# Attention and feed forward on eight cores: the chain of a projection split in three parts in the feed forward

## The edit

`after_project` is split. On VectorE, `projected` ends with the second layer norm's shift, `scaled` is the maximum and its scales, `rounded` the subtraction that ends the rounding. `projected(t+2)` stays at the end of round t; `scaled` comes in the next round after evictions 0 and 1, `rounded` after evictions 2 and 3. The output of tile t-2 moves back: its sums from after eviction 1 to after eviction 3, its shift from after eviction 3 to after eviction 5, its last operation from after eviction 5 to after eviction 7. ScalarE is put in the matching order, and SyncE issues the transpose of `xq` before the next loads and the transposes of `hq`.

```diff
@@ VectorE
-                def after_project(t):
+                def projected(t):
...
                     shift(k, d_n2)
+                def scaled(t):
+                    q = t % 2
                     eng.wait_ge(a_xn, t + 1)
                     eng.reduce_max(out=hx[:, q, 0:1], in_=xn2[:], axis=AX,
                                    apply_absolute_value=True).then_inc(dve, c.up())
                     scales(hx[:, q, :], d_xk, wsc[:, 0:1])
+                def rounded(t):
                     eng.wait_ge(a_xq, t + 1)
                     eng.tensor_single_scalar(out=xq(t), in_=xq(t), scalar=-MAGIC,
                                              op=ALU.add).then_inc(d_xq, 1)
+                def after_project(t):
+                    projected(t)
+                    scaled(t)
+                    rounded(t)
...
                         after_up(t, 0)
                         after_up(t, 1)
-                    if t >= 2:
-                        k = down_sum(t - 2)
+                    if 1 <= t < NT - 1:
+                        scaled(t + 1)
                     if t < NT:
                         after_up(t, 2)
                         after_up(t, 3)
+                    if 1 <= t < NT - 1:
+                        rounded(t + 1)
                     if t >= 2:
-                        shift(k, d_n3)
+                        k = down_sum(t - 2)
                     if t < NT:
                         after_up(t, 4)
                         after_up(t, 5)
                     if t >= 2:
-                        down_out(t - 2, k)
+                        shift(k, d_n3)
                     if t < NT:
                         biggest(t, 0)
                         after_up(t, 6)
                         after_up(t, 7)
+                    if t >= 2:
+                        down_out(t - 2, k)
+                    if t < NT:
                         biggest(t, 1)
...
                         if t + 2 < NT:
-                            after_project(t + 2)
+                            projected(t + 2)
@@ ScalarE, round t (the functions hold what stood in line before)
+                    if t < NT:
+                        gelu(t, 0)
+                        gelu(t, 1)
+                    if 1 <= t < NT - 1:
+                        rounded(t + 1)
+                    if t < NT:
+                        for hg in range(2, 6):
+                            gelu(t, hg)
                     if t >= 2:
+                        output(t - 2)
                     if t < NT:
+                        gelu(t, 6)
+                        gelu(t, 7)
+                    if t >= 2:
+                        store_y(t - 2)
...
                         if t + 2 < NT:
-                            after_project(t + 2)
+                            projected(t + 2)
@@ SyncE
                 for t in range(NT):
+                    if 1 <= t < NT - 1:
+                        turn_x(t + 1)
                     if t + 3 < NT:
                         load_row(t + 3)
...
-                    if t + 2 < NT:
-                        turn_x(t + 2)
```

More of the change, by code:

```diff
@@ L1209, in _, with projected @@
                 final(1, 1)
-                def after_project(t):
+                def projected(t):
                     q = t % 2
-                    n1 = K1[t]
-                    n2 = K2[t]
                     eng.wait_ge(s_xr[q], 16 * (t // 2 + 1))
@@ L1217, in after_project @@
                     eng.activation(out=xr[:, q, :], in_=xr[:, q, :], func=AF.Identity,
-                                   bias=rv[:, n1 % 4, 2:3]).then_inc(a_xr, 1)
+                                   bias=rv[:, K1[t] % 4, 2:3]).then_inc(a_xr, 1)
+                    n2 = K2[t]
                     eng.wait_ge(d_n2, t + 1)
@@ L1233, in after_project, with gelu, output, store_y @@
                                    scale=hx[:, q, 1:2], bias=c1536[:]).then_inc(a_xq, 1)
-                after_project(0)
+                def gelu(t, hg):
+                    eng.wait_ge(d_h, 8 * t + hg + 1)
+                    part = hb[t % 2][:, hg * 512:hg * 512 + 512]
+                    eng.activation(out=part, in_=part, func=AF.Gelu).then_inc(a_h, 1)
+                def output(u):
+                    eng.wait_ge(d_n3, u + 1)
+                    eng.activation(out=x2(u), in_=x2(u), func=AF.Identity,
+                                   bias=rv[:, K3[u] % 4, 2:3]).then_inc(a_x3, 1)
+                def store_y(u):
+                    eng.wait_ge(d_y, u + 1)
+                    eng.dma_start(out=y_out[u * P:(u + 1) * P, :],
+                                  in_=osb[:]).then_inc(s_y, 16)
+                projected(0)
+                rounded(0)
                 final(2, 1)
-                after_project(1)
+                projected(1)
+                rounded(1)
                 final(3, 1)
@@ L1240, in _ @@
                     if t < NT:
[L1241 to L1244, removed]
-                    if t >= 2:
[L1246 to L1253, removed]
-                    if t < NT:
[L1255 to L1263, removed]
+                        gelu(t, 0)
[5 more added lines that the diff above has]
+                            gelu(t, hg)
+                    if t >= 2:
+                        output(t - 2)
+                    if t < NT:
+                        gelu(t, 6)
[3 more added lines that the diff above has]
+                    if t < NT:
                         eng.wait_ge(d_hk, t + 1)
```

## The computation

```python
x = x + layernorm(attention(layernorm(x), Wq, bq, Wk, bk, Wv, bv))
x = x + layernorm(ffn(layernorm(x), W1, b1, W2, b2))

def bitlinear(x, W, b):      # ternary weights, 8-bit activations
    w_scale = clip(mean(abs(W)), EPS, None)
    Wq = clip(round(W / w_scale), -1, 1) * w_scale
    x_scale = clip(max(abs(x), axis=-1, keepdims=True), EPS, None)
    xq = clip(round(x * (127 / x_scale)), -128, 127) * (x_scale / 127)
    return einsum('bnd,hd->bnh', xq, Wq) + b

def ffn(x, W1, b1, W2, b2):  # 1024 -> 4096 -> 1024
    return bitlinear(gelu(bitlinear(x, W1, b1)), W2, b2)
```

## The kernel as it stood

| | |
|---|---|
| time, median of 3 | 2802.18 us (2799.44 to 2804.99) |
| profiled execution, its time | 2821.5 us |
| its span (slowest core, core 7) | 2819.9 us; cores 2773.5 to 2819.9 |
| PE busy | 2460.7 us (87%) |
| DVE busy | 1659.7 us (59%) |
| ACT busy | 1153.1 us (41%) |
| issue of the first and the last transpose of `xqt` from `zn` (14 of them) | 2268.6 and 2743.1 us |

### One profiled run, no edit

The page is one execution under the profiler, slowest core; times in us unless marked ns, Lnnn a source line. Parts: engine busy times, 40 slices in busy tenths (PEclk is TensorE's granted clock), DMA queues, the critical chain, the costliest instruction groups (busy, mean ns, idle before and its releaser), DMA issues.

```text
span 2819.9 us, 38963 instructions; the slowest of 8 cores (2773.5 to 2819.9 us)
## 1 busy us (share of the span) xinstructions
PE 2460.7 (87%) x10468; PEld 1048.5 (37%) x10468; DVE 1659.7 (59%) x3507; ACT 1153.1 (41%) x2194; POOL 666.9 (24%) x647
## 2 busy tenths in 40 slices
PE   4599999999999997789989989989996678988898
PEld 2244443334343443333333333333442233333333
DVE  5446666666666655344566666665453566666665
ACT  2445555555555555454322222333332333333332
POOL 1323333333333332223222222222320000000000
PEclk9799999999999998887888888888898899999999
DMA  6727777877777789886666676675457532333322
GB/s 188 200 75 187 187 184 177 182 184 187 185 185 183 175 200 232 209 197 164 155 159 153 163 178 155 179 165 107 103 107 129 164 66 67 74 75 68 75 53 60
DMA packets 731815, 418.38 MB, mean 148 GB/s; under 512 B 651728, under 2 KB 651728, under 8 KB 727120
## 3 DMA queue, kind: packets, MB, share of 16 engines
q1 hardware_dynamic: 672640, 272.72, 46.1%
q10 hardware_dynamic: 57168, 138.44, 15.3%
q0 software_dynamic: 1792, 4.73, 0.8%
HBM read 201.86 MB, written 56.62 MB: 92 GB/s over the span
## 4 chain that ended last, share of the span: by engine, by line
PE 36%; DVE 19%; ACT 17%; issue 15%; DMA 6%; ACTq 4%; DVEq 1%; POOL 1%; SPq 1%; POOLq 0%
PE bank L477 16%; PE bank L492 15%; DMA pt<-pbuf 5%; ACT vr L1074 5%; ACT pbuf L1127 3%; DVE s L900 2%; DVE cm L881 2%; ACT hq L1269 2%; ACTq L1085 2%; PE bank L555 2%; DVE mh L752 2%; PE bank L566 1%; ACTq L1079 1%; DVE hh L972 1%; DVE sc L833 1%
## 5 line engine op out<-in xcount | busy, mean ns | idle before, releaser
L492 PE MATMUL bank<-vr,pt 128*128 128x512 f16 x4096 | 1040.8, 400 | 70.2 <-DMA pt<-pbuf 70.0
L492 PEld LDWEIGHTS bank<-vr,pt 128*128 128x128 f16 x4096 | 415.2, 102 | 614.1 <-issue 284.4
L477 PE MATMUL bank<-kb,qs 128*128 128x512 f16 x2048 | 573.6, 406 | 72.7 <-ACT bank L1172 67.5
L736 DVE SCALAR_TENSOR_TENSOR z<-z,al,bank 128x512 f32<-128x512 f32 x480 | 356.1, 745 | 335.9 <-PE bank L492 330.1
L1127 ACT ACTIVATE pbuf<-bank,nb,kcol 128x512 f16<-128x512 f32 x256 | 198.8, 776 | 753.8 <-DVE nb L757 753.8
L477 PE MATMUL bank<-tb,qs 128*128 128x512 f16 x1536 | 428.0, 404 | 52.5 <-DVE cm L847 52.5
L365 POOL TENSOR_TENSOR tb<-kb 128x512 f16<-128x512 f16 x128 | 149.8, 1170 | 1200.4 <-DMA kb<-vr 1179.1
L477 PEld LDWEIGHTS bank<-kb,qs 128*128 128x128 f16 x2048 | 204.8, 103 | 368.7 <-issue 221.7
L555 PE MATMUL bank<-w1a,xqt 128*128 128x512 fp8e4 x896 | 235.4, 407 | 80.0 <-DVE h L965 67.8
L477 PEld LDWEIGHTS bank<-tb,qs 128*128 128x128 f16 x1536 | 153.9, 103 | 273.3 <-issue 166.0
L1194 ACT COPY sc<-bank 128x512 f32<-128x512 f32 x128 | 74.9, 585 | 375.6 <-PE bank L477 266.3
(11 more groups left out here) (135 smaller groups left out, 2286.9 us busy)
## 6 DMA issues: line engine op xcount, KB each, us to landing
xb<-x_in ACTq DMA_DIRECT2D x108, 512.0 KB, 4.8
xn_scr<-vr ACTq DMA_DIRECT2D x128, 256.0 KB, 2.6
vr<-xn_scr ACTq DMA_DIRECT2D x128, 256.0 KB, 3.4
wstream<-w1t SPq DMA_DIRECT2D x32, 1024.0 KB, 7.0
wstream<-w2t SPq DMA_DIRECT2D x32, 1024.0 KB, 7.0
xb<-x_in SPq DMA_DIRECT2D x20, 512.0 KB, 5.1
w_scr<-wo SPq DMA_DIRECT2D x32, 256.0 KB, 7.3
xr<-x_in SPq DMA_DIRECT2D x16, 512.0 KB, 4.5
```

The lines of the kernel that those rows point to most:

```text
L477: mm = eng.matmul(out[:], qs[:, p, slot, i, :], src(i), start=(first and i == 0), stop=(i == 3), skip_group_check=True)
L492: mm = eng.matmul(ZB[b][:], pt[:, a, s % 2, kt, :], vt(kap, kt // 4)[:, half * 512:half * 512 + 512], start=(kt == 0), stop=(kt == 7))
L736: eng.scalar_tensor_tensor(out=dst, in0=dst, scalar=al[:, a, s % 2:s % 2 + 1], in1=ZB[b][:], op0=ALU.mult, op1=ALU.add).then_inc(d_z, 1)
```

## Measured

Run time went down by 2.4%.

The changed kernel took 2738.42 us (median of four runs: 2731.91, 2736.71, 2740.13 and 2787.67), the kernel before 2803.59 us; the ratio is 0.9764, with a 95% interval of 0.9741 to 0.9787: 65 us faster. In some executions of either kernel (that of 2787.67 us here, and many on the chip of the experiments) the cores of one half of the chip were granted a lower clock and took longer, so what follows compares the feed forward of cores that kept theirs, not whole times.

What follows compares the result with a forecast made beforehand. VectorE's serial round was taken to bound each feed-forward tile: 3.6 us saved in each of 13 full tiles, 47 us, plus some 2 us in the first, 2802 - 49 = 2753 us, stated as 2754 us, range 2744 to 2771.

Steps and rivals of the forecast that it cites:

- That VectorE and not TensorE set the period: Feed forward, 16 token tiles: VectorE's own serial round sets the 36.5 us period; TensorE needs less, 31.9 us.
- The forecast's 31.9 us for TensorE: TensorE's need per feed-forward tile: 146 matmuls at the 0.219 us of the down product.
- the waits of 1.55, 1.55 and 0.82 us would be filled: VectorE's waits before row maximum, rounding and second maximum: evictions and output fill them, saving 1.4, 1.4 and 0.8 us.
- No new wait: Rounded tile transposed a whole tile ahead, banks 7 and 0 read well before the next projection: no new wait seen.
- the sum of what is saved: Feed forward: 3.6 us in each of 13 full tiles, 47 us, plus some 2 us in the first: 49 us.
- some 2 us in the first tile: First feed-forward tile: some 2 us saved, added to the 47 us of the 13 full tiles.
- The first term: One full feed-forward tile: VectorE's round falls from 36.5 to 32.9 us, saving 3.6 us.
- perhaps a little less: VectorE's wait before the output, in the 32.9 us round: expected to shrink perhaps a little, with no size given.
- The second term: Outside twelve full rounds: 3.6 us for a thirteenth full tile, some 2 us for the first, last two tiles unchanged.
- The way to end slower: Feed forward: busier TensorE is granted 0.8 of its clock, 39.9 us a tile, 2850 us; slower overall given 0.03.

## Review

### Why the forecast had the cause right and the size too small

A round is the time from VectorE's first eviction of one tile of `up` to its first of the next. The twelve rounds 2 to 13 are full, with an output and a projection in each; round 1 has no output yet, and from round 14 on there is no projection.

The main cause of the 65 us: before, VectorE's serial round set the period of each tile (36.7 us in the full rounds), with 52.0 us of waits for ScalarE in the twelve full rounds at four places; the change put evictions and the output into those waits, 4.5 us of them are left, and the twelve rounds became 49.2 us shorter, the whole feed forward 61.7 us.

**That VectorE and not TensorE set the period: right.** In the kernel before two full rounds took 36.52 us each though TensorE's granted clock was 1.00 in one and 0.95 in the other, and with only the output moved two neighbouring rounds took 35.04 us each, again at 1.00 and 0.95. With 2.28 us of VectorE's work added to the changed kernel a round grew by 2.1 us; with 2.2 us taken away it fell only by 1.1 us to 31.5, where TensorE was busy all the time. The forecast's 31.9 us for TensorE was 0.4 too high, and harmless.

**That the waits of 1.55, 1.55 and 0.82 us would be filled: right.** They measured 0.20, 0.19 and 0 us. "No new wait" held but for one of 0.98 us, VectorE's for TensorE at the start of round 2.

**The step that failed is the sum of what is saved, 47 us for thirteen full tiles and "some 2 us in the first tile", too small in two of its terms by about the same amount.** Either error alone would have left the time inside the range (2747 us by the sum); both together give 2740 us, below its end of 2744.

**The first term: 3.6 us for one full round, too small by 0.5 us, 6.0 us in twelve.** It left the wait before the output's last operation at its old size, "perhaps a little less". That wait was 0.48 us, ended by ScalarE's shift of the residual, and it went whole: 1.35 + 1.36 + 0.82 + 0.48 = 4.0 us, against 4.1 us measured in the mean of the full rounds; the tenth left over is of the size of the 0.09 us by which VectorE's operations overlap where they don't wait. With only the output moved a full round fell from 36.52 to 35.04 us, which is 0.82 + 0.48 and twice 0.09; with only the chain split the wait before the output fell to 0.14 us.

**The second term: everything around the twelve full rounds.** It gave 12.5 us, where the forecast had 5.6: 3.6 us for the thirteenth tile that it counted as full, 2 for the first tile, for which it gave no working, and nothing at the end. That is 6.9 us too few:

- Before round 1, 5.8 us. Maximum, scales and rounding of the coming tile stood ahead of the round's first eviction, and now stand behind it. Round 0 is rid of them (35.0 us before, 29.3 after), and round 14 has them in its place. There they cost nothing: with no projection left TensorE sets the time of round 14, busy 23.25 of its 23.83 us. Every kernel with the split has this gain (56.5 to 57.2 us up to round 1 on all cores), and the one with the moved output alone doesn't (62.6 to 63.2).
- Round 1, 5.4 us. It has no output in it, and VectorE waited there also for TensorE, which it had held up: 1.83 and 0.97 us before two evictions. These are now filled together with the two waits of 1.55 us. The lines of the kernel before:

```profile
2272.92 0.75 DVE L965 SCALAR_TENSOR_TENSOR h<-bank,hx,b1b 128x512 f32<-128x512 f32 x1 [1.83 <-PE bank L555]
2274.65 0.75 DVE L965 SCALAR_TENSOR_TENSOR h<-bank,hx,b1b 128x512 f32<-128x512 f32 x1 [0.97 <-PE bank L555]
```

- Round 14 to the end, 1.3 us. Here the clock does count: the last stall before was 2.15 us, and the eight matmuls of the group behind it took 3.4 us instead of 1.7; with 0.52 us of stall all ran at full pace. That this is the clock's doing shows within one execution: with only the output moved this stretch took 77.1 to 77.2 us on four cores, and 75.4 on the four whose matmuls all ran at full pace there.

```profile
2743.75 3.14 PE L555 MATMUL bank<-w1a,xqt 128*128 128x512 fp8e4 x7 [2.15 <-DVE h L965]
2663.81 1.67 PE L555 MATMUL bank<-w1a,xqt 128*128 128x512 fp8e4 x7 [0.52 <-DVE h L978]
```

The first line is of the kernel before, the second of the changed one.

**The way to end slower, that a busier TensorE is granted 0.8 of the clock and a tile takes 39.9 us: not seen in the changed kernel's profiled execution, and not excluded in general.** On its slowest core the clock of rounds 1 to 13 rose from 0.96 to 1.00. But with 2.2 us of VectorE's work taken away two cores of eight went down to a granted clock of 0.81 and 38.3 us a round, while the other six, with TensorE as busy, stayed at 1.00. What picks the cores is not shown; on such a core TensorE sets the time and the gain of this change would largely be gone (an estimate: the 38.3 us that its matmuls then take are more than the 36.7 us a round of the kernel before, so both kernels would be held at it).

With the terms put right (49.2 + 5.8 + 5.4 + 1.3 = 61.7 us) the forecast would have been 2802 - 62 = 2740 us. Of the measured 65 us, 3.5 lie in the attention, which the change doesn't touch, and stay open. The range reached only 10 us below the likeliest time, as if only the clock could be wrong, and not the count at the ends.

### What to carry to other kernels

Where two engines work in turns and one of them hardly idles, find whose serial round, its waits included, is as long as the period: every wait in it that independent work can fill is worth its own length, and a stall of the other engine may be moved or made longer at no cost as long as that engine keeps some idle time in the round. Do the sum for each wait of that round, small ones too, and then by itself for the first and the last rounds: a piece moved behind the pair of operations that the other engine waits for is gained once at the start, and paid back at the end only if the same engine still sets the time there. When the period is within a few per cent of the other engine's busy time (32.4 against 31.6 us here), further gains in this chain are worth only that difference: VectorE still waits some 80 us in the twelve full rounds (44.0 us for ScalarE before the roundings of `hq`, 19.4 for GpSimd, 17.0 for ScalarE before the residual), but filling all of it would give no more than the 13 us that lie between 32.6 and 31.5 us a round.

### What the hardware showed that was not expected

The length of a stall alone doesn't tell whether TensorE's clock falls behind it. In the kernel before one of 3.45 us was followed by matmuls at full pace, and a shorter one of 2.15 us by slow ones:

```profile
2377.07 1.67 PE L555 MATMUL bank<-w1a,xqt 128*128 128x512 fp8e4 x7 [3.45 <-DVE h L965]
...
2450.28 3.15 PE L555 MATMUL bank<-w1a,xqt 128*128 128x512 fp8e4 x7 [2.15 <-DVE h L965]
```

In the kernel with VectorE's work added to, a stall of 2.78 us was followed by matmuls at full pace (1.67 us for seven) and one of 2.71 us by slow ones (3.11 us for seven), some 70 us apart:

```profile
2458.05 3.11 PE L555 MATMUL bank<-w1a,xqt 128*128 128x512 fp8e4 x7 [2.71 <-DVE h L978]
...
2527.66 1.67 PE L555 MATMUL bank<-w1a,xqt 128*128 128x512 fp8e4 x7 [2.78 <-DVE h L978]
```

Behind the stalls of 0.2 to 0.7 us in the changed kernel's full rounds no group ran slow. Behind the longer stalls the fallen clock is the lower of the two levels, 1.2 against 2.4 GHz: the slow matmuls of 512 columns follow each other at 0.43 us, the others at 0.216. The Trainium skill, "TensorE: Matmul & The Clock Gate", section "Wait — 56ns, not 53.3ns?", gives 426.7 and 215.7 ns for the two levels, and the trace agrees. On the two cores that were granted 0.81 in the run with less work for VectorE, matmuls followed each other at 0.26 us, between the two.

VectorE's operations kept their durations wherever they were put: two evictions 1.40 to 1.41 us and a maximum over 2048 columns 2.28 us before and after the change. Of the four round lengths expected for the experiments from such sums (35.2, 33.6, 34.5 and 31.6 us) the measured ones, 35.16, 33.22, 34.42 and on six cores 31.5 us, lie within 0.1 us three times and within 0.4 once.
